# Gates and queries of the first layer in four column strips, and a new order of all its slots

### Which function is being tuned?

```python
x = x + tanh(g_xattn[0]) * xattn0(layernorm(x), ctx, ctx)    # 16 heads, softmax over 375 keys
# gated recurrence over the 32 sequences, on layernorm(x):
def step(c, xt):
    ft = sigmoid(xt @ wf.T + c @ uf.T + bf)
    it = sigmoid(xt @ wi.T + c @ ui.T + bi)
    gt = tanh(xt @ wc.T + c @ uc.T + bc)
    return ft * c + it * gt
h = tanh(x @ wo.T + c_final @ uo.T + bo)
x = x + tanh(g_ffn[0]) * h
# second layer: attention with 16 heads of width 64, then 64 experts, 8 for each row
```

### What does the change do?

The products of the queries and of the three gates, until now on all 128 columns of the array, are made as four products on 32 columns each, as the weighted values already are. The gates g and i are computed one sequence later than before (`late`), beside the weighted values of the sequence before; the queries and gate f stand beside the other half of the weighted values. All other slots are laid anew, and within a quarter each engine's order is another. In the second layer only the signature of `run` changes.

```diff
 ORDER_A = [
-    (0, "pre", "ctxT", "dve"), (1, "post", "va1", "dve"), (2, "pre", "k0", "act"), (2, "post", "wo", "dve"),
-    (4, "pre", "k1", "act"), (4, "pre", "xT", "dve"), (5, "pre", "q", "dve"), (5, "post", "lnT", "act"),
-    (6, "post", "h_in", "act"), (6, "pre", "v2", "dve"), (8, "post", "gate_f", "act"), (9, "own", "r0", "act"),
-    (11, "post", "gate_g", "act"), (12, "own", "va0", "dve"), (13, "own", "r1", "act"), (15, "pre", "v01", "dve"),
-    (15, "post", "gate_i", "act"),
+    (1, "late", "gate_g", "act"), (1, "post", "va1", "dve"), (2, "late", "gate_i", "act"), (2, "pre", "xT", "dve"),
+    (3, "pre", "ctxT", "dve"), (4, "post", "wo", "dve"), (5, "pre", "k0", "act"), (7, "pre", "v2", "dve"),
+    (8, "post", "lnT", "act"), (9, "pre", "v01", "dve"), (9, "own", "r0", "act"), (11, "post", "h_in", "act"),
+    (12, "pre", "q", "dve"), (12, "post", "gate_f", "act"), (12, "own", "va0", "dve"), (14, "own", "r1", "act"),
+    (15, "pre", "k1", "act"),
 ]
...
+    OFFSET = {"pre": 1, "own": 0, "post": -1, "late": -2}
...
 # TensorE
+                def in_strips(out, products):
+
+                    for m in range(CC):
+                        steps = [(weight, of, c) for weight, of in products for c in range(CC)]
+                        for a, (weight, of, c) in enumerate(steps):
+                            for r in range(4):
+                                mm = pe.matmul(out[32 * r:32 * r + 32, m * NQ:(m + 1) * NQ],
+                                               weight[:, c, m * P + 32 * r:m * P + 32 * r + 32], of[:, c, :],
+                                               start=(a == 0), stop=(a == len(steps) - 1))
+                    return mm
...
-                    for m in range(CC):
-                        for c in range(CC):
-                            mm = pe.matmul(misc[:, m * NQ:(m + 1) * NQ], w["wq0"][:, c, m * P:(m + 1) * P], xT[:, c, :],
-                                           start=(c == 0), stop=(c == CC - 1))
-                    left(mm, "q")
+                    left(in_strips(misc, [(w["wq0"], xT)]), "q")
...
+                        left(in_strips(misc, [(w[f"w{wname}T"], x1T), (w[f"u{wname}T"], w["cT"])]), f"gate_{g}")
...
                         turn(i, n)
                         turn(i, n + 1)
-                        uses.run(hooks, i, n, par, first, last)
+                        uses.run(hooks, i, n, par)
                         next_scores(i, par, g, last)
-                        uses.run(hooks, i, n + 1, par, first, last)
+                        uses.run(hooks, i, n + 1, par)
+                        uses.run(hooks, i, n + 2, par)
                         turn(i, n + 2)
                         turn(i, n + 3)
-                        uses.run(hooks, i, n + 2, par, first, last)
-                        uses.run(hooks, i, n + 3, par, first, last)
+                        uses.run(hooks, i, n + 3, par)
...
-                uses.run(hooks, NB, None, 0, last=True)
+                uses.run(hooks, NB, None, 0)
+                uses.run(hooks, NB + 1, None, 1)
...
 # ScalarE
                         keep_turned(i, n)
-                        uses.run(hooks, i, n, par, first, last)
+                        uses.run(hooks, i, n, par)
                         keep_turned(i, n + 1)
-                        uses.run(hooks, i, n + 1, par, first, last)
                         next_exponentials(i, par, n, last)
-                        keep_turned(i, n + 2)
                         next_exponentials(i, par, n + 1, last)
-                        uses.run(hooks, i, n + 2, par, first, last)
+                        uses.run(hooks, i, n + 1, par)
                         next_exponentials(i, par, n + 2, last)
                         next_exponentials(i, par, n + 3, last)
-                        uses.run(hooks, i, n + 3, par, first, last)
+                        uses.run(hooks, i, n + 2, par)
+                        keep_turned(i, n + 2)
+                        uses.run(hooks, i, n + 3, par)
...
 # VectorE
-                    if n == 3 and not first:
+                    if n == 4 and not first:
                         moments_y(i - 1)
-                    if n == 4 and not first:
+                    if n == 6 and not first:
                         norm_y(i - 1)
                     if n == 8:
                         inverse(i, par, 0)
-                    if n == 10:
+                    if n == 12:
                         inverse(i, par, 1)
...
-                        uses.run(hooks, i, n, par, first, last)
+                        uses.run(hooks, i, n, par)
                         parts(i, n, par, first, last)
-                        next_maximum(i, par, n, last)
-                        next_maximum(i, par, n + 1, last)
-                        uses.run(hooks, i, n + 1, par, first, last)
-                        parts(i, n + 1, par, first, last)
-                        keep_turned(i, n + 3)
-                        next_maximum(i, par, n + 2, last)
-                        next_maximum(i, par, n + 3, last)
-                        uses.run(hooks, i, n + 2, par, first, last)
-                        parts(i, n + 2, par, first, last)
-                        uses.run(hooks, i, n + 3, par, first, last)
-                        parts(i, n + 3, par, first, last)
+                        for m in range(4):
+                            next_maximum(i, par, n + m, last)
+                        for m in range(1, 4):
+                            if m == 3:
+                                keep_turned(i, n + 3)
+                            uses.run(hooks, i, n + m, par)
+                            parts(i, n + m, par, first, last)
```

More of the change, by code:

```diff
@@ L91, in __init__, with done_in @@
         self.n = {(lane, k): sum(x[1] == k and x[3] == lane for x in order)
-                  for lane in set(self.lane.values()) for k in ("pre", "post", "own")}
+                  for lane in set(self.lane.values()) for k in self.OFFSET}
+    OFFSET = {"pre": 1, "own": 0, "post": -1, "late": -2}
+    def done_in(self, i, kind):
+        return 0 <= i + self.OFFSET[kind] < self.n_seq
     def before(self, i, name):
         lane = self.lane[name]
[L97 to L104, removed]
-        else:
-            base = i * (pre + own + post) + (pre - post)
-            has = {"own", "post"} | ({"pre"} if not (const and i == self.n_seq - 1) else set())
+        if isinstance(i, int):
+            past = sum(self.n[lane, kind] * self.done_in(c, kind) for c in range(-1, i) for kind in self.OFFSET)
+        else:
+            past = i * sum(self.n[lane, kind] for kind in self.OFFSET) + sum(self.n[lane, kind] * by for kind, by in self.OFFSET.items())
         k = 0
@@ L110, in before @@
             if x == name:
-                return base + k
-            k += kind in has and of == lane
+                return past + k
+            k += of == lane and (not isinstance(i, int) or self.done_in(i, kind))
         raise KeyError(name)
@@ L119, in out, with run @@
         kind = next(k for _, k, x, _ in self.order if x == name)
-        return self.before(j + {"pre": -1, "post": 1, "own": 0}[kind], name) + 1
-    def run(self, hooks, i, h, par, first=False, last=False):
+        return self.before(j - self.OFFSET[kind], name) + 1
+    def run(self, hooks, i, h, par):
         for slot, kind, name, _ in self.order:
-            if (h is not None and slot != h) or name not in hooks:
+            if (h is not None and slot != h) or name not in hooks or not self.done_in(i, kind):
                 continue
[L127 to L132, removed]
+            hooks[name](i + self.OFFSET[kind], par if kind in ("own", "late") else 1 - par, self.before(i, name))
 def walk(eng, n_seq, body):
@@ L468, in layer0_phase @@
     for one, other in (("ctxT", "k0"), ("ctxT", "k1"), ("ctxT", "v01"), ("ctxT", "v2"), ("xT", "q"), ("va1", "wo"), ("wo", "lnT"),
-                       ("lnT", "gate_f"), ("lnT", "gate_i"), ("lnT", "gate_g"), ("lnT", "h_in")):
+                       ("lnT", "gate_f"), ("lnT", "h_in"), ("gate_g", "gate_i")):
         assert place(one) < place(other)
-    last_post = later("gate_f", "gate_i", "gate_g", "h_in")
+    LAST_GATE = "gate_i"
     with ExitStack() as es:
@@ L703, in _ @@
                          "gate_f": gate("f"), "gate_i": gate("i"), "gate_g": gate("g"), "h_in": h_into}
-                uses.run(hooks, -1, None, 1, first=True)
+                uses.run(hooks, -1, None, 1)
                 pe.wait_ge(padded, 3)
@@ L740, in _ @@
                 hooks["lnT"] = busy_lnT
-                uses.run(hooks, NB, None, 0, last=True)
+                uses.run(hooks, NB, None, 0)
+                uses.run(hooks, NB + 1, None, 1)
                 turn_nothing(14)
                 pe.wait_ge(updated, 4 * NB)
-                freed(pe, NB - 1, last_post)
+                freed(pe, NB - 1, LAST_GATE)
                 for c in range(CC):
@@ L939, in update @@
                 def update(p):
```

(25 more changed lines are left out.)

### What does the profiler show before the change?

One profiled execution on the slowest core, in us unless ns is written; L12 is line 12 of the kernel. 1 busy time (PEld: TensorE's weight loads), 2 busy tenths in 40 slices (PEclk: granted clock), 3 DMA queues, 4 the chain that ended last, 5 costly groups with the idle time before them and its releaser, 6 DMA issues. The chain is left out here.

```text
span 2413.2 us, 62831 instructions
## 1 busy us (share of the span) xinstructions
PE 2325.0 (96%) x19918; PEld 1793.5 (74%) x19919; DVE 1545.2 (64%) x4805; ACT 1543.3 (64%) x4682; POOL 757.2 (31%) x1087
## 2 busy tenths in 40 slices
PE   7999999999999799999999999999999969999986
PEld 5787787877877466767677667676766759999975
DVE  4777777777776356666666666666666654444447
ACT  2777777777776356656666665665666637787770
POOL 2000000000000013423433433342343347777771
PEclk8999999999999999999999999999999989999998
DMA  5111111111110501111111111111111077777779
GB/s 164 37 48 48 38 48 45 45 48 38 48 46 13 168 12 54 54 36 45 54 48 34 54 52 29 54 54 30 51 54 42 29 208 225 230 229 229 216 271 378
DMA packets 156447, 217.46 MB, mean 90 GB/s; under 512 B 25273, under 2 KB 120555, under 8 KB 156179
## 3 DMA queue, kind: packets, MB, share of 16 engines
q1 hardware_dynamic: 125474, 147.26, 20.7%
q0 software_dynamic: 26544, 60.21, 7.5%
q10 hardware_dynamic: 4160, 6.55, 0.7%
HBM read 121.88 MB, written 100.42 MB: 92 GB/s over the span
## 5 line engine op out<-in xcount | busy, mean ns | idle before, releaser
L766 ACT ACTIVATE prob<-bank,nmax 112x375 f32<-112x375 f32 x512 | 291.8, 579 | 83.1 <-DVE nmax L844 79.1
L1456 ACT ACTIVATE wup<-bank,nmax 112x375 f32<-112x375 f32 x512 | 294.4, 585 | 67.7 <-DVE nmax L1560 66.4
L844 DVE TENSOR_REDUCE nmax<-bank 112x1 f32<-112x375 f32 x512 | 254.9, 540 | 68.1 <-PE bank L588 68.1
L1560 DVE TENSOR_REDUCE nmax<-bank 112x1 f32<-112x375 f32 x512 | 255.6, 541 | 29.9 <-PE bank L1257 28.7
L1884 POOL DMA_INDIRECT expert_rows<-rows,ids x248 | 237.3, 957 | 78.6 <-issue 55.6
L1462 ACT COPY pT<-bank 128x336 f32<-128x336 f32 x512 | 201.2, 450 | 58.3 <-PE bank L1264 54.2
L1020 POOL TENSOR_TENSOR stats<-stats,neg_half 112x1 f32<-112x1 f32 x64 | 35.2, 549 | 616.2 <-DVE stats L874 612.2
L1320 PE MATMUL bank<-wup,wk 128*128 128x375 f32 x512 | 207.7, 499 | 4.4 <-DVE wup L1633 3.5
L595 PE MATMUL bank<-ident,prob 112*128 112x112 f32 x1536 | 199.6, 263 | 6.6 <-ACT prob L766 1.3
L1264 PEld LDWEIGHTS bank<-ident,wup 112*128 112x128 f32 x1536 | 163.1, 142 | 56.7 <-issue 34.7
L1849 POOL TENSOR_TENSOR stats<-stats,neg_half 112x1 f32<-112x1 f32 x64 | 35.7, 558 | 538.2 <-DVE stats L1591 536.2
(11 more groups left out here) (293 smaller groups left out, 5228.3 us busy)
## 6 DMA issues: line engine op xcount, KB each, us to landing
xr<-expert_rows SPq DMA_DIRECT2D x274, 129.0 KB
wup<-expert_results SPq DMA_DIRECT2D x14, 1024.0 KB, 18.1
wdn<-expert_results SPq DMA_DIRECT2D x14, 1024.0 KB, 20.5
wdn<-in_L_ffn_W_down_dram SPq DMA_DIRECT2D x8, 1024.0 KB, 12.1
expert_rows<-nowhere SPq DMA_DIRECT2D x56, 129.0 KB, 2.8
x_and_h_in<-stage SPq DMA_DIRECT2D x32, 224.0 KB, 2.4
xt<-x_and_h_in SPq DMA_DIRECT2D x32, 224.0 KB, 3.7
context_turned<-ctxT SPq DMA_DIRECT2D x32, 187.5 KB, 2.2
```

The lines of the kernel that those rows point to most:

```text
L766: nc.scalar.activation(prob[:, n % RING, :NK], s_bank[r][:NQ, :NK], ACT.Exp, bias=nmax[:, r:r + 1], accum_out=rsum[:, par, h:h + 1]).then_ ...
L844: nc.vector.tensor_reduce(nmax[:, r:r + 1], s_bank[r][:NQ, :NK], AX, ALU.max, negate=True).then_inc(maxed, 1)
L1456: nc.scalar.activation(prob[:, n % RING, :NK], s_bank[r][:NQ, :NK], ACT.Exp, bias=nmax[:, r:r + 1], accum_out=rsum[:, par, n:n + 1]).then_ ...
L1560: nc.vector.tensor_reduce(nmax[:, r:r + 1], s_bank[r][:NQ, :NK], AX, ALU.max, negate=True).then_inc(maxed, 1)
```

### How fast was the old version?

| | us |
|---|---|
| time, median of 3 | 2414.81 |
| span of the profiled execution | 2413.2 |
| TensorE matmuls busy in it | 2325.0 (96%) |
| VectorE busy | 1545.2 (64%) |
| ScalarE busy | 1543.3 (64%) |
| in the 300 us from 400 to 700: TensorE idle before matmuls | 1.7 |

### What did the forecast say?

The prediction took TensorE to bound the first layer: 5.5 us of new waits less 1.2 us saved by strips, 4.3 us per sequence, about 133 us over some 31 sequences plus about 2 for the tail, forecast 2550 us, range 2485 to 2600.

### Faster or slower?

Change in run time: +10.1%.

The kernel became slower, and by more than forecast: 2658.49 us (median of 4 runs, 2657.64 to 2663.16) against 2415.92 us beside it, ratio 1.1008, 95% interval 1.0992 to 1.1024. That is 242.6 us, or 7.58 us for each of the 32 sequences. All of it is in the first layer: the first scores of the second layer start at 821.1 us of the span before and at 1069.8 us after, 248.7 us later, and the profiled spans differ by 248.2 (2413.2 and 2661.4).

The account below looks back on a forecast made before the run.

Parts of the forecast that it names:

- TensorE bounds the first layer, about 2 us idle in 300: First layer: TensorE sets the time, 23.16 us per sequence from scores to scores, matmuls idle only about 2 us in 300.
- Strips save 1.2 us for a sequence: Queries and three gates on TensorE: 28 products fall from 6.4 to 5.2 us per sequence, at 0.187 us each in strips.
- ScalarE's late copies make TensorE wait about 5.5 us for each sequence: Turning head n+4 waits for ScalarE's copy behind four exponentials: 2.2 to 2.6, 1.0 and 2.1 us in quarters two to four.
- Net 4.3 us for a sequence, about 133 us: First layer: 5.5 us of waits less 1.2 saved, over some 31 sequences; the tail adds about 2 us.
- 2377 us, if TensorE reached each turning late enough that no copy held it: Strongest opposing case: only the strips' saving counts, 32 x 1.2 = 38 us less; chance of any faster result 0.09.

### Why the prediction had the direction and missed the size

The kernel took 2658.5 us where the one before took 2415.9, 242.6 us more. The main cause is that copies of turned heads stand late in a quarter. ScalarE copies out the third head of each quarter behind all four exponentials instead of behind the first, and TensorE may not turn the head two places on before that copy. With that one copy moved in the kernel before, and nothing else, it took 2618.0 us against 2416.35, so 201.7 us by itself, about 30 of them for a lower clock. With the copies put forward again in the changed kernel, ScalarE's and VectorE's together, it fell from 2658.5 to 2518.0 us. The two numbers need not agree: that edit moved more than one copy, left ScalarE's behind two exponentials, and stood in another order of TensorE's work.

- **TensorE bounds the first layer, about 2 us idle in 300.** Right, for the kernel before (1.7 us); this made the new waits count.
- **Strips save 1.2 us for a sequence.** Nearly right in the new order: the queries, the three gates and both halves of the weighted values take 7.97 us (0.80 + 1.53 + 1.56 + 1.65 + 1.16 + 1.27) against 9.02 (0.98 + 1.88 + 1.81 + 1.77 + 2 x 1.29), 1.05 us less. The forecast took 0.187 us for a set of four strips from the time of its weight loading alone; from start to start it was 0.19. The place beside the weighted values was needed for it: with strips put alone into the old order the kernel took 2410.8 us, only 6 us less, as each lone block of strips pays at both ends. With the full products put back into the new order it took 2724.9 us, so the strips did not make the loss.
- **ScalarE's late copies make TensorE wait about 5.5 us for each sequence.** Right as a sum: at full clock the waits are 2.43 us in the second quarter, 0.28 + 0.38 in the third and 2.21 in the fourth, together 5.30, against 2.2 to 2.6, 1.0 and 2.1 forecast. The reason was only partly right. VectorE's copy of the quarter's fourth head, now behind four maxima and the state's update, was not in the forecast; in the second quarter it ended at 513.13 us where ScalarE's ended at 512.85, so ScalarE's copy put forward alone would probably have left the next head waiting. No run moved VectorE's alone. In the fourth quarter it is not the turning that waits but the keys' product ahead of it, for a bank that ScalarE empties of the inverse, also behind the four exponentials.
- **Net 4.3 us for a sequence, about 133 us.** Here the step failed: the sum held nothing for two costs that the runs show. The first is the clock, taken at full speed. After the new idle gaps of 2.2 to 2.4 us the granted clock fell to 0.50 to 0.54 in many sequences, before never in the steady part. With 46 idle transpositions for each sequence in those gaps the clock stayed at 1.00 from 120 to 900 us and the kernel took 2598.6 us, 60 us less. The page "TensorE: Matmul & The Clock Gate" of the Trainium skill says, under The HAM clock gate, that the gate has two states, half rate and full rate, and follows how busy the engine has been; the rows agree, with 1.2 GHz behind the gaps and 2.4 GHz where they are filled. The second is in the other pieces. A sequence at full clock takes 28.52 us, 5.36 more than before, and 5.30 of waits less 1.05 saved leave 1.1 us, 35 us in 32 sequences, in steps of 0.1 to 0.2 us. The sum had priced each piece from its start to the next one's, as in a full pipeline; the piece ahead of a wait takes its whole time: 0.60 us for the values' third chunk ahead of the 2.43 us, where the table has 0.43.
- **2377 us, if TensorE reached each turning late enough that no copy held it.** It did not; TensorE reached each turning about when reckoned.

Put together: 32 x (5.30 - 1.05 + 1.1) = 171 us from the order of work at full clock, and 60 us from the clock as the filled gaps show it, 231 of the measured 243. The other 12 us, in the first and last sequences and in single longer ones, were not divided. What stays open too: with the copies forward the kernel was still 101 us above the one before, with waits of 1.32, 0.28 and 1.11 us in each sequence, 87 us in 32. Moving gate i and the values' first chunks from the long quarters to the short ones, and the keys' first half ahead of the scores, gave 20 us of it; 82 were left, with waits of 0.81, 1.20 and 0.28 us. What these waits owe to the slots and what to the order within a quarter was not separated.

### What carries over to other kernels?

In a tuned pipeline where one engine is full, a copy that frees a bank for it belongs ahead of the long run of work on the copying engine, not behind: for every such copy, on every copying engine, reckon from the traces when it ends and when the full engine gets to its next use. When a forecast says that the full engine will wait two microseconds at a time, add the clock to the forecast: here it was 60 us on top of 171. And price the piece ahead of a wait to its end: here this and the other small differences came to 35 us. Four quarters of 8.3, 6.1, 8.7 and 5.4 us looked like a cause of their own, but making them more even gave only 20 us.

### What did the runs show of the hardware?

- In the changed kernel idle gaps of 2.2 to 2.4 us on TensorE were followed by half clock in many sequences and by none in others, with the same gap of 2.43 us; the slow stretches came with TensorE already busy again, 0.9 us after the first gap shown had ended, and one lasted from 527.6 to about 534.6 us. With the gaps filled the clock was 1.00 from 120 to 900 us.
- In the kernel before with one copy moved, whose longest gap was 2.50 us, some sequences had a clock of 1.00 and others of 0.94.
- With the copies put forward in the changed kernel, the gaps of 1.1 and 1.3 us never showed a lower clock between 120 and 800 us.
- Four strips of 32 columns with float32 and 112 rows stream at 0.19 us for a full set (1.53 us for eight sets), full products at 0.22 us, but a lone block of strips among full-array work lengthened its neighbours by 0.05 to 0.10 us on each side, so that little was left (6 us for the whole kernel).
